# Values stored by column, and three moves in VectorE's order, in the first layer of a two-layer model

## The chip, the core and the metric

The program runs on one core of a Trainium2 chip. The core has five engines that run side by side, each through its own list of instructions in order: TensorE (PE in the rows; its weight loads are PEld), VectorE (DVE), ScalarE (ACT), GpSimd (POOL) and SyncE (SP), which issues the transfers. Engines wait for each other through semaphores. The metric is the device time of one execution in microseconds (us), lower is better.

## The reference, cut to what matters

Input x is 4 x 1024 tokens of 128 numbers. Two layers follow each other; each adds an attention part and a feed-forward part to x. Only the first layer's attention is touched by the change:

```python
x = L0_attn_x                                  # (4, 1024, 128)
xn = _layernorm(x)
qkv = jnp.einsum('bnm,fm->bnf', xn, Wqkv)      # 384 columns
qkv = qkv.reshape(b, n, 16, -1)                # 16 heads of 24: 8 q, 8 k, 8 v
q, k, v = qkv[..., :8], qkv[..., 8:16], qkv[..., 16:24]
scores = jnp.einsum('bnhd,bngd->bnhg', q, k) / 8.0   # heads against heads, inside one token
attn = softmax(scores)
out = jnp.einsum('bnhg,bngd->bnhd', attn, v)
x = x + out.reshape(b, n, 128) @ Wproj.T + bproj + fp4_ffn(xn)
...
xn = _layernorm(x)                             # second layer: delta-rule attention,
x = x + deltanet(xn) + moe(xn)                 # and 16 experts, 4 of them per token
```

The attention of the first layer runs over the 16 heads of one token, not over tokens. `fp4_ffn` is a gated feed-forward net whose inputs and weights are rounded to a grid of 4-bit numbers, with one scale for 16 neighbours ("quantization").

## The kernel before, in words

A token lies on a partition, so 128 tokens make a tile; the 4096 tokens are 32 tiles, in eight groups of four. The first part of the program (the functions `..._layer0`) loops over g = 0 to 8. In pass g it works on two groups at once: the first layer of group g, and, for group m = g - 1, the second layer's router and its 16 experts, which need no more than the normalized new x of that group. Pass 0 has no experts; pass 8 has only experts. The second part, the delta-rule attention of layer 1, starts when all of this is done, and the change does not touch it.

VectorE's order in a pass is written out by hand in the loop at the end of `vector_layer0`. For each of the four tiles `scores(g, i)` multiplies q of every head with k of every head (one instruction of 16 x 16 x 8 = 2048 products per partition, line 630) and adds up runs of 8 (line 633). Between these stand `router_logits(m)` (from line 653, it needs TensorE's product of line 562) and `router_combine(m)` (from line 662, it needs ScalarE's exponential of line 403). Then come the row maxima (708, 709), gate times up (714), the moments of the next group's x (596 to 601), the quantization of `hid` (244 to 255; its end lets TensorE turn `hid`), the next group's normalized x (604, 605), the sums of the softmax (724, 725), and four times `values(g, i)`: 2048 products of a probability with a value (643) and sums over runs of 16 (645). After line 731 the attention is ready and TensorE may turn it. VectorE then quantizes the next group's xn in two pieces: six instructions before x_new, three after its moments. x_new (740) waits for the output product of line 510; its moments, and then, after a square root on ScalarE (381), its normalization (604, 605 again) end the pass. TensorE turns this xn2 at the head of the next pass.

The 384 columns of `qkv` lie in memory as the weights have them: head by head, 8 q, 8 k, 8 v. So in the score product both operands are read in runs of 8 neighbours. In the value product the probabilities are read in runs of 16 neighbours, but the inner index of the values is the head, and two heads' values lie 24 numbers (96 bytes) apart:

```python
x_v = qkv[:, g % 2, i, :].rearrange("p (g c) -> p c g", c=3 * DH0)[:, 2 * DH0:3 * DH0, :][:, None, :, :]
```

TensorE's and ScalarE's orders are fixed too: a loop over the 17 expert steps e, with the first layer's pieces tied to certain steps (`PE_PIECES`, `ACT_PIECES`): hid turned at steps 7 to 10, attention at 12, xq (the quantized xn of the next group) at 16. The weights of `wqkvT` are turned once by TensorE at the start and copied by ScalarE (`copy_weights`, line 299). GpSimd adds up the experts' outputs (line 280).

Of the kernel before, what the change touches and what calls it, by code (L numbers as in the profile page):

```python
# [7 lines left out]
ALU = mybir.AluOpType  # L8
ACT = mybir.ActivationFunctionType
# [6 lines left out]
def build_program(  # L16
# [7 lines left out]
    B, T, D = x.shape  # L24
# [5 lines left out]
    DH0 = D // HEADS0  # L30
# [21 lines left out]
    with ExitStack() as ctx:  # L52
# [3 lines left out]
        def sem(name):  # L56
            return ctx.enter_context(nc.semaphore(name))
# [15 lines left out]
        def sb0(name, shape, dt=F32):  # L73
            return layer0.enter_context(nc.sbuf_tensor(name, shape, dt))
# [11 lines left out]
        wqkvT = sb0("wqkvT", [P, 3 * D])  # L86
# [26 lines left out]
        qkv = sb0("qkv", [P, 2, GT, 3 * D])  # L113
# [34 lines left out]
        s_tp = sem("weights_turned")  # L148
        s_tc = sem("weights_turned_copied")
# [36 lines left out]
        TP, BANK_A, BANK_B = banks[0], banks[1], banks[2]  # L186
# [11 lines left out]
        def nth_var2(g):  # L198
            return min(2 * g + 3, 2 * NG)
# [30 lines left out]
        def quantize(eng, link, nblk, src, dst, outer, part=(0, 9)):  # L230

            n = nblk * BLK
            y, m = qy[:, 0:n], qm[:, 0:n]
            s, r = qs[:, 0:nblk], qr[:, 0:nblk]

            def blocks(v):
                return v.rearrange("p (o b k) -> p o b k", o=outer, k=BLK)

            def per_block(v):
                v = v.rearrange("p (o b) -> p o b", o=outer)  # L240
                return v[:, :, :, None].to_broadcast([P, outer, nblk // outer, BLK])

            if part[0] == 0:
                link(eng.tensor_reduce(s.rearrange("p (o b) -> p o b", o=outer), src, AX_X, ALU.max,
                                       apply_absolute_value=True))
                link(eng.tensor_scalar(s, s, 1.0 / 6.0, 1e-12, ALU.mult, ALU.max))
                link(eng.reciprocal(r, s))
                link(eng.tensor_tensor(blocks(y), src, per_block(r), ALU.mult))

                link(eng.tensor_scalar(m.bitcast(I32), y.bitcast(I32), 0x7F800000, None, ALU.bitwise_and))  # L250
                link(eng.tensor_scalar(m, m, 1.0, MAGIC, ALU.max, ALU.mult))
            if part[1] == 9:
                link(eng.scalar_tensor_tensor(out=y, in0=y, scalar=BELOW, in1=m, op0=ALU.mult, op1=ALU.add))
                link(eng.tensor_tensor(y, y, m, ALU.subtract))
                return eng.tensor_tensor(dst, blocks(y), per_block(s), ALU.mult)
# [38 lines left out]
        def scalar_layer0(act):  # L294
            a = nc.scalar

            def copy_weights(dst, n, src):
                act.wait_ge(s_tp, n + 1)
                a.activation(dst, src, ACT.Copy).then_inc(s_tc, 1)

            copy_weights(wqkvT[:], 0, TP[:, 0:3 * D])
            copy_weights(wprojT[:], 1, TP[:, 0:D])
            copy_weights(b1_t[:], 2, TP[:, 0:UNITS])
            copy_weights(wgT[:], 3, TP[:, 0:FP])
# [275 lines left out]
        def vector_layer0(dve):  # L580
# [3 lines left out]
            def link(ins):  # L584
                chain[0] += 1
                ins.then_inc(s_chain, 1)
                dve.wait_ge(s_chain, chain[0])
# [19 lines left out]
            def moments1(g):  # L607
                if g:
                    dve.wait_ge(s_txn, 2 * g - 1)
                moments(X[:, group(g), :], sum1, xn1, scale1, s_var)  # L610

            def normalized1(g):
                dve.wait_ge(s_std, nth_var1(g))
                normalized(xn1, scale1, s_xn)
                dve.wait_ge(s_xn, 2 * g + 1)

            def quantize_xn(g, part):
                if part[1] == 9 and g:
                    dve.wait_ge(s_txn, 2 * g)
                done = quantize(v, link, GTOK // BLK, xn1[:].rearrange("p i (b k) -> p i b k", k=BLK),  # L620
                                xq[:].rearrange("p i (b k) -> p i b k", k=BLK), GT, part)
                if part[1] == 9:
                    done.then_inc(s_xn, 1)

            full = [P, HEADS0, HEADS0, DH0]

            def scores(g, i):
                dve.wait_ge(s_qkvc, g * GT + i + 1)
                heads = qkv[:, g % 2, i, :].rearrange("p (h c) -> p h c", c=3 * DH0)
                link(v.tensor_tensor(prod[:, i % 2, :].rearrange("p (h g d) -> p h g d", h=HEADS0, d=DH0),  # L630
                                     heads[:, :, None, 0:DH0].to_broadcast(full),
                                     heads[:, None, :, DH0:2 * DH0].to_broadcast(full), ALU.mult))
                red = v.tensor_reduce(score[:, i, :], prod[:, i % 2, :].rearrange("p (n d) -> p n d", d=DH0), AX_X, ALU.add)
                if i == GT - 1:
                    link(red)
# [2 lines left out]

            def values(g, i):
                p = score[:, i, :].rearrange("p (h g) -> p h g", h=HEADS0)[:, :, None, :]  # L640
                x_v = qkv[:, g % 2, i, :].rearrange("p (g c) -> p c g", c=3 * DH0)[:, 2 * DH0:3 * DH0, :][:, None, :, :]
                wide = [P, HEADS0, DH0, HEADS0]
                link(v.tensor_tensor(prod[:, i % 2, :].rearrange("p (h d g) -> p h d g", h=HEADS0, d=DH0),  # L643
                                     p.to_broadcast(wide), x_v.to_broadcast(wide), ALU.mult))
                red = v.tensor_reduce(attn[:, i, :], prod[:, i % 2, :].rearrange("p (n g) -> p n g", g=HEADS0), AX_X, ALU.add)  # L645
                if i == GT - 1:
                    link(red)
# [47 lines left out]
            for g in range(NG + 1):  # L695
                l0, nxt, m = g < NG, g + 1 < NG, g - 1
                if l0:
                    scores(g, 0)
                if m >= 0:
                    router_logits(m)  # L700
                if l0:
                    scores(g, 1)
                if m >= 0:
                    router_combine(m)
                if l0:
                    scores(g, 2)
                    scores(g, 3)
                    link(v.tensor_reduce(smax[:], rows, AX_X, ALU.max))
                    v.tensor_tensor(rows, rows, smax[:, :, None].to_broadcast([P, GT * HEADS0, HEADS0]), ALU.subtract)\
                     .then_inc(s_score, 1)  # L710
                    dve.wait_ge(s_silu, g + 1)
                    if g:
                        dve.wait_ge(s_thid, g * GT)
                    link(v.tensor_tensor(hid[:, :, 0:FF], gated[:], up[:], ALU.mult))
                if nxt:
                    moments1(g + 1)
                if l0:
                    hb = hid[:, :, 0:FF].rearrange("p i (b k) -> p i b k", k=BLK)
                    quantize(v, link, GT * FF // BLK, hb, hb, GT).then_inc(s_hq, 1)
                if nxt:  # L720
                    normalized1(g + 1)
                if l0:
                    dve.wait_ge(s_prob, g + 1)
                    link(v.tensor_reduce(sden[:], rows, AX_X, ALU.add))
                    v.reciprocal(sden[:], sden[:])
                    if g:
                        dve.wait_ge(s_tat, g)
                    for i in range(GT):
                        values(g, i)
                    ao = attn[:].rearrange("p i (h d) -> p (i h) d", d=DH0)  # L730
                    v.tensor_tensor(ao, ao, sden[:, :, None].to_broadcast([P, GT * HEADS0, DH0]), ALU.mult).then_inc(s_attn, 1)
                if nxt:
                    quantize_xn(g + 1, (0, 6))
                if l0:
                    dve.wait_ge(s_out0, g + 1)
                    dve.wait_ge(s_xplus, g + 1)
                    if g:
                        dve.wait_ge(s_xkept, g)
                        dve.wait_ge(s_tx2, 2 * g - 1)
                    v.tensor_tensor(x_new[:], x_plus[:], BANK_A[:, :].rearrange("p (i d) -> p i d", d=D), ALU.add).then_inc(s_xnew, 1)  # L740
                    dve.wait_ge(s_xnew, g + 1)
                    moments(x_new[:], sum2, xn2, scale2, s_var)
                if nxt:
                    quantize_xn(g + 1, (6, 9))
                if l0:
                    dve.wait_ge(s_std, nth_var2(g))
                    normalized(xn2, scale2, s_xn2)
# [1290 lines left out]
```

## Time and profile before

| what | value |
|---|---|
| median of 3 runs | 2847.59 us (2838.71 to 2857.29) |
| profiled execution, its own time | 2842.73 us |
| span of its profile | 2841.1 us |
| TensorE busy | 2111.6 us, 74% of the span |
| VectorE busy | 1827.9 us, 64% |
| ScalarE busy | 1541.1 us, 54% |
| GpSimd busy | 1063.1 us, 37% |
| first part of the program (both layers' work on the nine passes) | ends at about 912 us |

The profile gives, for each engine, when it worked and what ended its idle time. A share of the whole span is a mean over two parts with different limits, so the rows further down are from the first part: its passes 1 to 7 look alike, and pass 5 (TensorE turns the attention of group 4 at 520.52 us and that of group 5 at 622.92 us) stands for them.

### The profile page before, as it was taken

How to read it: one execution, taken by the hardware profiler on the slowest of the kernel's cores; microseconds unless marked ns; L12 is line 12 of the kernel's file. 1: busy time of each engine (PE TensorE's matmuls, PEld its weight loads, DVE VectorE, ACT ScalarE, POOL GpSimd, SP SyncE). 2: the span in 40 equal slices, each digit the busy share in tenths (PEclk: the TensorE clock that was granted, in tenths of full speed). 3: DMA queues.
4: the chain of work that ended last, by engine and by line, in shares of the span. 5: the costliest groups of instructions: out<-in, count | busy, mean ns of one | idle time of the engine just before them, and what ended most of it. 6: DMA issues, size and time to landing. Idle time of an engine off the chain costs nothing.

```text
span 2841.1 us, 56860 instructions
## 1 busy us (share of the span) xinstructions
PE 2111.6 (74%) x19725; PEld 1702.3 (60%) x19725; DVE 1827.9 (64%) x2822; ACT 1541.1 (54%) x3075; POOL 1063.1 (37%) x1408
## 2 busy tenths in 40 slices
PE   3378777777777356888887887887887887887782
PEld 1255555555555244777776776776776776776672
DVE  6897898888761255666676666676665666665331
ACT  2166556657546355565665565666665665664220
POOL 0033343433433023543551552652551652562410
PEclk9799989989989557788888888898888897888765
DMA  3000000000001545665665665666576676765422
GB/s 102 0 1 1 1 1 1 1 1 1 1 1 38 123 100 134 162 155 154 175 169 139 163 162 143 165 163 159 157 160 149 159 168 151 164 154 144 106 67 68
DMA packets 664214, 288.63 MB, mean 102 GB/s; under 512 B 220898, under 2 KB 648882, under 8 KB 663858
## 3 DMA queue, kind: packets, MB, share of 16 engines
q1 hardware_dynamic: 663858, 284.33, 41.2%
q8 instruction: 169, 2.77, 0.4%
q14 instruction: 187, 1.53, 0.2%
HBM read 141.66 MB, written 142.65 MB: 100 GB/s over the span
## 4 chain that ended last, share of the span: by engine, by line
PE 29%; DVE 22%; issue 11%; DMA 11%; ACT 10%; SPq 9%; POOL 6%; POOLq 0%; ACTq 0%; DVEq 0%
DVE prod L643 6%; DMA corner<-dinv_d 5%; PE psum L1520 5%; PE psum L1570 4%; POOL blocks_x L1235 3%; DVE attn L645 3%; POOL block_prod L1233 3%; PE psum L499 2%; PE psum L480 2%; PE psum L1567 2%; PE psum L471 2%; DMA dinv_d<-blocks_l 2%; SPq L1133 2%; PE psum L1596 2%; DMA worst_d<-worst 1%
## 5 line engine op out<-in xcount | busy, mean ns | idle before, releaser
L280 POOL TENSOR_TENSOR moe_sum<-moe_sum,weighted 128x512 f32<-128x512 f32 x128 | 258.1, 2016 | 493.9 <-ACT weighted L355 491.6
L499 PEld LDWEIGHTS psum<-w_all,hidden 128*128 128x128 f32 x2048 | 253.4, 195 | 76.4 <-issue 75.4
L480 PE MATMUL psum<-xn2T,w_all 128*128 128x512 f32 x512 | 265.5, 632 | 37.4 <-ACT hidden L339 37.4
L499 PE MATMUL psum<-w_all,hidden 128*128 128x128 f32 x2048 | 254.7, 279 | 15.4 <-ACT hidden L339 15.4
L1235 POOL TENSOR_TENSOR blocks_x<-blocks_x,block_prod 128x30 f32<-128x30 f32 (+14 forms) x480 | 248.9, 519 | 39.7 <-POOL block_prod L1233 2.4
L1253 POOL TENSOR_TENSOR rhs<-k_tok,neg_gamma 128x512 f32<-128x512 f32 x64 | 67.8, 1059 | 483.4 <-PE psum L1570 483.0
L1233 POOL TENSOR_TENSOR block_prod<-blocks_l,blocks_x 128x30 f32<-128x30 f32 (+14 forms) x480 | 226.1, 471 | 36.4
L339 ACT ACTIVATE hidden<-psum,b_t 128x512 f32<-128x512 f32 x256 | 173.0, 691 | 67.3 <-PE psum L480 66.4
L1520 PE MATMUL psum<-xn2T,w_kq 128*128 128x262 f32 x448 | 174.4, 556 | 35.8 <-DVE pmat L1935 35.8
L1570 PE MATMUL psum<-rhs,inv_t 128*128 128x64 f32 x1024 | 195.7, 374 | 0.0
L1570 PEld LDWEIGHTS psum<-rhs,inv_t 128*128 128x128 f32 x1024 | 195.3, 292 | 0.0
L355 ACT ACTIVATE weighted<-psum,combine 128x128 f32<-128x128 f32 x480 | 136.9, 368 | 104.9 <-PE psum L499 104.9
L1799 DVE TENSOR_REDUCE u_bound<-u_tok 128x64 f32<-128x512 f32 x64 | 43.9, 686 | 216.1 <-ACT u_tok L1393 216.1
L1808 DVE SCALAR_TENSOR_TENSOR k_cols<-psum,conv_kq,k_cols 128x512 f32<-128x512 f32 x192 | 143.6, 748 | 48.1 <-ACT k_cols L1398 44.2
L1466 ACT ACTIVATE decay<-decay,bias_s 128x128 f32<-128x128 f32 x512 | 156.4, 388 | 31.8 <-DVE bias_s L1892 29.1
L643 DVE TENSOR_TENSOR prod<-score,qkv 128x2048 f32<-128x2048 f32 x32 | 173.1, 5409 | 0.0
L1556 PE MATMUL psum<-corner,lower_b 32*32 32x32 f32 x2048 | 52.2, 206 | 159.8 <-DMA corner<-dinv_d 154.3
L1393 ACT ACTIVATE u_tok<-psum 128x512 f32<-128x512 f32 x64 | 38.2, 597 | 237.9 <-PE psum L1570 237.9
L480 PEld LDWEIGHTS psum<-xn2T,w_all 128*128 128x128 f32 x512 | 94.7, 204 | 112.7 <-issue 52.8
L1808 DVE SCALAR_TENSOR_TENSOR v_cols<-psum,conv_vg,v_cols 128x512 f32<-128x512 f32 x192 | 143.1, 745 | 26.3 <-ACT v_cols L1428 24.0
L1520 PEld LDWEIGHTS psum<-xn2T,w_kq 128*128 128x128 f32 x448 | 122.1, 286 | 63.3 <-DVE pmat L1935 37.5
L1556 PEld LDWEIGHTS psum<-corner,lower_b 32*32 32x32 f32 x2048 | 46.3, 121 | 173.7 <-issue 173.7
(258 smaller groups left out, 5217.7 us busy)
## 6 DMA issues: line engine op xcount, KB each, us to landing
decay<-g_d SPq DMA_DIRECT2D x65, 512.0 KB, 8.9
lower_d<-lower SPq DMA_DIRECT2D x64, 512.0 KB, 3.9
lower_b<-lower_d SPq DMA_DIRECT2D x64, 512.0 KB, 5.6
y_in<-y_d SPq DMA_DIRECT2D x73, 256.0 KB, 3.3
q_cols_d<-q_cols SPq DMA_DIRECT2D x64, 256.0 KB, 5.5
k_rows_d<-k_tok SPq DMA_DIRECT2D x64, 256.0 KB, 3.3
gamma<-gamma_d SPq DMA_DIRECT2D x128, 128.0 KB, 4.5
v_gate_d<-gate SPq DMA_DIRECT2D x64, 256.0 KB, 5.8
```

Of the source, the lines that this page charges most:

```text
L280: g_.tensor_tensor(moe_sum[:], moe_sum[:], weighted[:, n % 2], ALU.add).then_inc(s_acc, 1)
L339: a.activation(hidden[:, e % 3, k, :], H1_BANKS[u % 3][:, :], ACT.Gelu, bias=b1_t[:, u:u + 1]).then_inc(s_hg, 1)
L355: last = a.activation(dst[:, i, :], src[:, i * P:(i + 1) * P], ACT.Copy, scale=combine[:, m % 2, i, e:e + 1])
L480: t_.matmul(H1_BANKS[u % 3][:, :], w1_all[:, e, k * P:(k + 1) * P], xn2T[:, m * GTOK:(m + 1) * GTOK], start=True, stop=True).then_inc(s_h1, 1)
L499: last = t_.matmul(bank[:, i * P:(i + 1) * P], hidden[:, e % 3, k, i * P:(i + 1) * P], w2_all[:, e * HT + k, :], start=(k == 0), stop=(k = ...
L643: link(v.tensor_tensor(prod[:, i % 2, :].rearrange("p (h d g) -> p h d g", h=HEADS0, d=DH0), p.to_broadcast(wide), x_v.to_broadcast(wide), ...
L1233: then(g.tensor_tensor(prod, blocks_l[:, j, j + 1:BL][:, :, None].to_broadcast([P, m, j]), blocks_x[:, j, 0:j][:, None, :].to_broadcast([P ...
L1235: then(g.tensor_tensor(blocks_x[:, j + 1:BL, 0:j], blocks_x[:, j + 1:BL, 0:j], prod, ALU.subtract))
L1466: last = x.activation(decay[:, s % 2, i, :], decay[:, s % 2, i, :], ACT.Exp, bias=bias_s[:, i:i + 1])
L1520: last = t_.matmul(extended(bank_pair)[:, 2 * j:2 * j + 2, :], w, x_s[:, 2 * j:2 * j + 2, s * P - HALO:(s + 1) * P], start=True, stop=True)
L1570: last = t_.matmul(P7[:, col(HP * b + h, DH)], inv_t[:, sl, h * B + b, :], rhs[:, sl, h, b, 0, :], start=False, stop=(b == B - 1 and h == ...
L1808: v.scalar_tensor_tensor(out=dst, in0=extended(bank_pair)[:, :, k:k + P], scalar=at, in1=dst, op0=ALU.mult, op1=ALU.add).then_inc(chain if ...
```

## The change

Two things change. First, the columns of `wqkvT` are put in another order when ScalarE copies them (three instructions in place of one): all q, head by head; all k, head by head; and all v by column, with the 16 heads side by side. Nothing is added for this in the loop; `qkv` comes out of the product in the new order, and the three places that read it say so. The value product's inner index now walks over 16 neighbours.

Second, VectorE's order: `scores` is split into products and sums. The product of tile 0 of the next group moves to the end of the pass before, between the moments of x_new and its normalization. Tile 1's product and sum come ahead of `router_logits`, and tile 2's ahead of `router_combine`. The three last instructions of xn's quantization move ahead of x_new.

```diff
-            copy_weights(wqkvT[:], 0, TP[:, 0:3 * D])
+            act.wait_ge(s_tp, 1)
+            by_head = TP[:, 0:3 * D].rearrange("p (h c) -> p h c", c=3 * DH0)
+            for k in range(2):
+                a.activation(wqkvT[:, k * D:(k + 1) * D].rearrange("p (h d) -> p h d", d=DH0),
+                             by_head[:, :, k * DH0:(k + 1) * DH0], ACT.Copy)
+            a.activation(wqkvT[:, 2 * D:3 * D].rearrange("p (d h) -> p h d", d=DH0),
+                         by_head[:, :, 2 * DH0:3 * DH0], ACT.Copy).then_inc(s_tc, 1)
...
-            def scores(g, i):
+            def score_products(g, i):
                 dve.wait_ge(s_qkvc, g * GT + i + 1)
-                heads = qkv[:, g % 2, i, :].rearrange("p (h c) -> p h c", c=3 * DH0)
+                q_h, k_h = (qkv[:, g % 2, i, n * D:(n + 1) * D].rearrange("p (h d) -> p h d", d=DH0) for n in range(2))
                 link(v.tensor_tensor(prod[:, i % 2, :].rearrange("p (h g d) -> p h g d", h=HEADS0, d=DH0),
-                                     heads[:, :, None, 0:DH0].to_broadcast(full),
-                                     heads[:, None, :, DH0:2 * DH0].to_broadcast(full), ALU.mult))
+                                     q_h[:, :, None, :].to_broadcast(full), k_h[:, None, :, :].to_broadcast(full), ALU.mult))
+
+            def score_sums(i):
...
-                x_v = qkv[:, g % 2, i, :].rearrange("p (g c) -> p c g", c=3 * DH0)[:, 2 * DH0:3 * DH0, :][:, None, :, :]
+                x_v = qkv[:, g % 2, i, 2 * D:3 * D].rearrange("p (d g) -> p d g", d=DH0)[:, None, :, :]
...
                 if l0:
-                    scores(g, 0)
+                    if g == 0:
+                        score_products(g, 0)
+                    score_sums(0)
+                    score_products(g, 1)
+                    score_sums(1)
                 if m >= 0:
                     router_logits(m)
                 if l0:
-                    scores(g, 1)
+                    score_products(g, 2)
+                    score_sums(2)
                 if m >= 0:
                     router_combine(m)
                 if l0:
-                    scores(g, 2)
-                    scores(g, 3)
+                    score_products(g, 3)
+                    score_sums(3)
...
                 if nxt:
-                    quantize_xn(g + 1, (0, 6))
+                    quantize_xn(g + 1, (0, 9))
...
                 if nxt:
-                    quantize_xn(g + 1, (6, 9))
+                    score_products(g + 1, 0)
```

VectorE, the end of a pass from x_new on, in the kernel before (sum2, scale2 and xn2 belong to x_new; qy, qm and xq to the next group's quantization):

```order
L740 TENSOR_TENSOR x_new<-x_plus,psum 128x512
L596 TENSOR_REDUCE sum2<-x_new 128x4
L597 TENSOR_SCALAR sum2<-sum2 128x4
L598 TENSOR_TENSOR xn2<-x_new,sum2 128x512
L599 TENSOR_TENSOR square<-xn2 128x512
L600 TENSOR_REDUCE scale2<-square 128x4
L601 TENSOR_SCALAR scale2<-scale2 128x4
L253 SCALAR_TENSOR_TENSOR qy<-qy,qm 128x512
L254 TENSOR_TENSOR qy<-qy,qm 128x512
L255 TENSOR_TENSOR xq<-qy,qs 128x512
L604 RECIPROCAL scale2<-scale2 128x4
L605 TENSOR_TENSOR xn2<-xn2,scale2 128x512
```

The same place in the changed kernel, where line numbers are 6 to 12 higher:

```order
L253 SCALAR_TENSOR_TENSOR qy<-qy,qm 128x512
L254 TENSOR_TENSOR qy<-qy,qm 128x512
L255 TENSOR_TENSOR xq<-qy,qs 128x512
L752 TENSOR_TENSOR x_new<-x_plus,psum 128x512
L602 TENSOR_REDUCE sum2<-x_new 128x4
L603 TENSOR_SCALAR sum2<-sum2 128x4
L604 TENSOR_TENSOR xn2<-x_new,sum2 128x512
L605 TENSOR_TENSOR square<-xn2 128x512
L606 TENSOR_REDUCE scale2<-square 128x4
L607 TENSOR_SCALAR scale2<-scale2 128x4
L636 TENSOR_TENSOR prod<-qkv 128x2048
L610 RECIPROCAL scale2<-scale2 128x4
```

The three quantization instructions moved ahead of x_new; in their place, where VectorE needs ScalarE's square root next, stands the next group's first product.

VectorE, the head of a pass up to the start of `router_combine`, in the kernel before:

```order
L630 TENSOR_TENSOR prod<-qkv 128x2048
L633 TENSOR_REDUCE score<-prod 128x256
L653 TENSOR_TENSOR logits<-psum,rb_bc 128x64
L654 TENSOR_TENSOR gates<-psum,rb_bc 128x128
L656 TENSOR_REDUCE row_max<-logits 128x4
L657 TENSOR_TENSOR logits<-logits,row_max 128x64
L630 TENSOR_TENSOR prod<-qkv 128x2048
L633 TENSOR_REDUCE score<-prod 128x256
L662 TENSOR_REDUCE row_tot<-logits 128x4
```

And in the changed kernel:

```order
L640 TENSOR_REDUCE score<-prod 128x256
L636 TENSOR_TENSOR prod<-qkv 128x2048
L640 TENSOR_REDUCE score<-prod 128x256
L660 TENSOR_TENSOR logits<-psum,rb_bc 128x64
L661 TENSOR_TENSOR gates<-psum,rb_bc 128x128
L663 TENSOR_REDUCE row_max<-logits 128x4
L664 TENSOR_TENSOR logits<-logits,row_max 128x64
L636 TENSOR_TENSOR prod<-qkv 128x2048
L640 TENSOR_REDUCE score<-prod 128x256
L669 TENSOR_REDUCE row_tot<-logits 128x4
```

When `router_combine` starts, three tiles' scores are done in place of two, so one product and one sum, not two of each, stand between it and the row maxima.

## Rows read from the trace of the kernel before

**Rows 1.** The page: span, and part 1 (busy us, share of the span, instructions)
```profile
span 2841.1 us, 56860 instructions
PE 2111.6 (74%) x19725; PEld 1702.3 (60%) x19725; DVE 1827.9 (64%) x2822; ACT 1541.1 (54%) x3075; POOL 1063.1 (37%) x1408
```

**Rows 2.** Windows: stretch, length, busy us of PE, PEld, DVE, ACT, POOL, clock, DMA
```profile
520.50:622.90 102.40, 77.77 (x424) 55.70 (x424) 87.63 (x80) 61.76 (x131) 40.32 (x19) 0.92 0.00 1
930.00:2841.00 1911.00, 1455.08 (x16308) 1238.75 (x16306) 1113.00 (x2172) 1037.18 (x2013) 759.74 (x1241) 0.80 0.60 146
```

**Rows 3.** Chain of waits in pass 5: start us, us, what
```profile
520.52 1.12 PE psum L421 x4
...
586.01 2.57 DVE hid L255
```

**Rows 4.** Timeline of PE, pass 5: start, us, line, tile, [idle before <-releaser]
```profile
542.65 0.63 PE L421 MATMUL psum<-ident,xn 128*128 128x128 f32 x4 [0.29 <-ACT xqT L319]
...
588.63 0.90 PE L421 MATMUL psum<-ident,hid 128*128 128x128 f32 x3 [5.46 <-DVE hid L255]
...
622.92 1.12 PE L421 MATMUL psum<-ident,attn 128*128 128x128 f32 x4 [9.64 <-DVE attn L731]
```

**Rows 5.** Groups of instructions: count, busy us, mean ns, idle before
```profile
L643 DVE TENSOR_TENSOR prod<-score,qkv 128x2048 f32<-128x2048 f32 x32 | 173.1, 5409 | 0.0
L630 DVE TENSOR_TENSOR prod<-qkv 128x2048 f32<-128x2048 f32 x32 | 75.5, 2361 | 0.0
```

**Rows 6.** Timeline of DVE, pass 5
```profile
536.92 0.69 DVE L605 TENSOR_TENSOR xn<-xn,scale 128x512 f32<-128x512 f32 x1
...
545.33 0.23 DVE L653 TENSOR_TENSOR logits<-psum,rb_bc 128x64 f32<-128x64 f32 x1 [3.19 <-PE psum L562]
...
554.57 0.22 DVE L662 TENSOR_REDUCE row_tot<-logits 128x4 f32<-128x64 f32 x1 [3.37 <-ACT logits L403]
...
558.36 2.28 DVE L630 TENSOR_TENSOR prod<-qkv 128x2048 f32<-128x2048 f32 x1
...
562.88 2.28 DVE L630 TENSOR_TENSOR prod<-qkv 128x2048 f32<-128x2048 f32 x1
...
591.15 5.17 DVE L643 TENSOR_TENSOR prod<-score,qkv 128x2048 f32<-128x2048 f32 x1
...
606.06 6.25 DVE L643 TENSOR_TENSOR prod<-score,qkv 128x2048 f32<-128x2048 f32 x1
...
622.17 0.69 DVE L731 TENSOR_TENSOR attn<-attn,sden 128x512 f32<-128x512 f32 x1
```

**Rows 7.** Windows in pass 5 (columns as in Rows 2): after two waits, and between
```profile
588.60:592.30 3.70, 3.67 (x7) 1.97 (x8) 3.60 (x5) 1.18 (x2) 0.00 (x0) 0.54 0.00 0
592.40:613.00 20.60, 19.22 (x116) 14.39 (x114) 20.50 (x6) 13.49 (x32) 9.29 (x4) 1.00 0.00 1
...
520.52:524.10 3.58, 3.58 (x9) 2.22 (x10) 2.62 (x6) 1.09 (x2) 0.00 (x0) 0.55 0.02 5
```

**Rows 8.** Timeline of POOL, pass 5
```profile
614.53 6.41 POOL L280 TENSOR_TENSOR moe_sum<-moe_sum,weighted 128x512 f32<-128x512 f32 x1 [1.08 <-ACT weighted L355]
```

**Rows 9.** Timeline of PE at the start, and in passes 0, 1, 6 and 7
```profile
28.69 0.90 PE L421 MATMUL psum<-ident,w_rows 128*128 128x128 f32 x3 [10.34 <-DVE w_rows L255]
...
114.35 1.12 PE L421 MATMUL psum<-ident,attn 128*128 128x128 f32 x4 [22.56 <-DVE attn L731]
...
180.17 0.90 PE L421 MATMUL psum<-ident,hid 128*128 128x128 f32 x3 [4.16 <-DVE hid L255]
...
213.67 1.11 PE L421 MATMUL psum<-ident,attn 128*128 128x128 f32 x4 [7.75 <-DVE attn L731]
...
725.32 1.12 PE L421 MATMUL psum<-ident,attn 128*128 128x128 f32 x4 [9.64 <-DVE attn L731]
...
789.43 0.55 PE L421 MATMUL psum<-ident,hid 128*128 128x128 f32 x3 [2.98 <-DVE hid L255]
...
822.14 1.11 PE L421 MATMUL psum<-ident,attn 128*128 128x128 f32 x4 [11.98 <-DVE attn L731]
```

## The prediction, on record before the changed kernel ran

> **What bounds the kernel now.** I read the page first, then the busy time by stretch, then the chain of waits of one pass, then TensorE's timeline for what it waits for, and VectorE's for what that is made of.
>
> The page shows no engine that is full: TensorE 74%, VectorE 64% [rows 1]. The stretches show why: two parts with different limits. From 930 us on the program is the second layer's attention, which the change leaves alone; it takes 1911 us and moves as a block [rows 2]. In the first part, one pass takes 102.4 us and VectorE is busy for 87.6 of them, TensorE for 77.8 [rows 2].
>
> The chain of waits in pass 5 goes through TensorE, VectorE and back. TensorE turns the attention of one group at 520.52 us, the chain reaches VectorE's quantization of hid, which ends at 586.01 + 2.57 = 588.58 [rows 3], and TensorE, which waited 5.46 us for that, turns hid at 588.63. It works until 613.28, then waits 9.64 us for the attention, and the next pass starts at 622.92 [rows 4]. Call the start of a pass T. Three legs make up the 102.4 us:
> - T to 34.05: TensorE and ScalarE (experts, output product, next group's gate and up products, router), until VectorE can start router_combine at 554.57, after a wait for ScalarE [rows 6].
> - 34.05 to 68.06: VectorE alone sets the pace, until hid is quantized.
> - 68.1 to 102.4: VectorE's four value products and sums (591.15 to 622.17, 31.0 us [rows 6]). TensorE needs 613.28 - 588.63 = 24.65 us for its own work here.
>
> **The value product.** It takes 5.17 us undisturbed [rows 6] and 5.41 in the mean; the score product, with as many products out of the same two buffers, takes 2.36 in the mean [rows 5]. Both read two operands, both re-read each of them by broadcast, both write one run of 2048. What differs is the inner step: the score product reads runs of 8 neighbours in both, the value product reads its values 24 numbers apart. After the change it reads runs of 16. The bounds of the new price are the row that it has now, 5.2, and the nearest row, 2.3; I take the nearest, since it differs only in the length of the run. A product and its sum then take 562.88 - 558.36 = 4.52 us [rows 6], so four take 18.1 in place of 31.0: 12.9 us less. Of these, 1 us is a collision: one product took 6.25 us [rows 6]. In return a GpSimd addition begun inside a value product stays open for 6.41 us, past the product's end [rows 8]; shorter products block it for less.
>
> Here a rule of the Trainium skill speaks for less. The page "Vector Engine (DVE) Microarchitecture Reference", section "Measured stream behaviour on trn2", lists 2.50 ns per column where both sources, or the destination alone, step by 24 words, but 1.73 where one source alone hops. Here one source alone steps, and 1.73 x 2048 gives an estimate of 3.54 us. By that, 5.17 - 3.54 = 1.63 us of the row is not the step and would stay, and the sum would be about 2761. The row's 5.17 us is 2.52 ns per element, the page's figure for two sources, so the trace does not agree with the page on this form.
>
> **The order.** At the end of a pass, xn2's normalization starts at 536.92 and ends at 537.61 [rows 6], and TensorE turns xn2 only at 542.65, held back by ScalarE and not by VectorE [rows 4]. The product that takes the place of three quantization instructions there (2.3 us for 2.1) has that 5 us as its cover. The three instructions now stand ahead of x_new, where VectorE has time: after the change its attention is ready before TensorE asks for it (below), and x_new waits for the output product anyway. Were that cover gone, they would cost their 2.1 us.
>
> At the head of the next pass there is one more sum, product and sum before router_logits: 537.61 + 2.26 + 4.52 = 544.4, still ahead of 545.33, when TensorE's logits come [rows 6]. So router_logits is not late, and its 3.19 us of waiting is filled. The third tile's pair goes into the 3.37 us before router_combine [rows 6], with the product gained earlier. The second leg loses one pair: 4.52 us.
>
> **TensorE's clock.** After each of the two waits its granted clock is 0.54 to 0.55 for some 3.6 us, the lower level, 1.2 GHz; between, it is 1.00, 2.4 GHz [rows 7]. The work of 3.67 us at 0.54 takes 2.0 at full clock, that of 3.58 at 0.55 takes 2.0: 1.7 and 1.6 us come back where the waits go.
>
> **The sum for one pass**, from T:
> - leg 1: 34.05 - 1.6 = 32.45
> - leg 2: 34.0 - 4.5 = 29.5, so hid is ready at 61.95. TensorE gets there at 588.63 - 5.46 - 520.52 - 1.6 = 61.05: it waits 0.9 in place of 5.46.
> - leg 3: TensorE 24.65 - 1.7 = 22.95, so it would turn the attention at 84.9. VectorE: 2.57 to the first value product, 18.1, and 0.75 for the last multiplication, together 21.4: 83.4. TensorE is last, by 1.5 us.
>
> A pass takes 84.9 in place of 102.4: 17.5 us less. The gain ends where TensorE becomes the limit.
>
> **All passes** [rows 9]:
> - Pass 0 has no experts, TensorE waits 22.56 us for VectorE; the scores are hidden behind gate and up. Gain: 4 x (7.5 - 4.52) = 11.9.
> - Pass 1 ends with waits of 4.16 and 7.75 us. VectorE gains 4.5 and 12.9, so both go, and one dip of the clock: 13.6.
> - Passes 2 to 6 run from 213.67 to 725.32, 102.3 each: 5 x 17.5 = 87.5.
> - Pass 7: 2.98 + 11.98 of waiting, and 1.6 + 1.7 of low clock: 18.3; VectorE's 4.5 + 12.9, and the 1.6 that it starts earlier, just cover this.
> - Behind it one dip less: 1.6.
> - The two added copies at the start lie ahead of 10.34 us in which TensorE waits for VectorE: nothing. Without that cover, under 1 us.
>
> The sum is 132.9. The profiled execution took 2842.73 us, 4.9 below the median of 2847.59, and the sum is made against it: 2709.8, so **2710**.
>
> **Rivals.**
> - *Half of the excess stays* (the probability row, re-read for every column, costs part of it). A product takes 3.7; VectorE needs 27.3 in leg 3 and is last at 89.25, TensorE waits and its clock dips again, 90.85: 11.5 less per pass. With 6 for pass 0 and 11.5 for passes 1 and 7 that is 87: **2756**. For it, the skill's figure above; against it, the score product, whose operands are re-read alike, at 2.3 us. 10%.
> - *The value product keeps its price*, as something else sets it. Only leg 2's 4.5 us come back, in seven passes: 31, **2811**. 5%.
> - *Slower: TensorE's clock does not hold.* Some 50 us of TensorE's work lie on legs 1 and 3 (58.7 us less its waits for ScalarE). If work without pauses were granted 0.54, as after the waits now, a pass would grow by 50 x (1/0.54 - 1) = 43 to 128 us, 25 more than now; over seven passes **3020**. It decides from a mean clock of 50 / (50 + 17.5) = 0.74 down. Against it: 1.00 over 20.6 us in which TensorE was busy for 19.2 [rows 7]. 3%.
> - *Nothing gained*, because a wait that I have not seen takes the place of both: 2%.
>
> **How the numbers follow.** The forecast has 80%. Around it: if VectorE and GpSimd collide once more per pass, TensorE's 1.5 us of lead in leg 3 are used up and leg 2 grows, by up to 2 us in each of seven passes: 2724. Downwards, TensorE's last 0.9 us of waiting (6 in all), longer dips in passes 1 and 7 than I took (3), and the spread of the runs, some 9 us to either side, together with the 3 to 4 us by which its waits for ScalarE may shift: 2689. I put the low end at 2684; the high end takes in the first rival, 2756. Less than 1% (28 us) is about what a measurement of this kernel cannot tell from no change. The value product at its old price is just beyond that. Faster by over 1%: 0.94; within 1%: 0.03; slower by over 1%: 0.03.
>
> **What would show it.** Right: the value product's group at 2.2 to 2.4 us; the pass at 84 to 87 us from one turning of the attention to the next; TensorE's wait for the attention gone or under 2 us, the one for hid under 2; its clock at 1.00 through the pass; router_logits still released by TensorE and router_combine by ScalarE. Wrong: a value product above 3; router_logits late, so that ScalarE's exponential waits for VectorE; or new waits of ScalarE for GpSimd's additions.

## The result, and the profile after

The changed kernel took 2733.43 us in the median (2726.87 to 2743.06, 4 runs) against 2847.42 before: ratio 0.9601, 95% interval 0.9558 to 0.9645. A second comparison gave 0.9594 (0.9567 to 0.9621). That is inside the predicted range and 23 us above the predicted 2710: 114 us were gained, where the sum had 133.

The first two lines of the page after, to be held against [rows 1]:

```profile
span 2734.0 us, 56869 instructions
PE 2120.0 (78%) x19725; PEld 1717.0 (63%) x19725; DVE 1753.8 (64%) x2822; ACT 1539.7 (56%) x3077; POOL 996.1 (36%) x1408
```

VectorE lost 74 us of busy time and the program 107 us of span. TensorE's busy time stayed nearly the same (2111.6 before, 2120.0 after), so what went was time in which TensorE waited. The two products, which answer to [rows 5] (columns: count, busy us, mean ns, idle before):

```profile
L636 DVE TENSOR_TENSOR prod<-qkv 128x2048 f32<-128x2048 f32 x32 | 82.9, 2591 | 0.0
L650 DVE TENSOR_TENSOR prod<-score,qkv 128x2048 f32<-128x2048 f32 x32 | 78.4, 2450 | 0.0
```

The value product (now line 650) fell from 5.41 to 2.45 us in the mean, to the price of the score product. The median of the 32 value products is 2.28. The means are higher because some products overlap work of GpSimd: those that do not took 2.23 to 2.29 us, those that do up to 3.40. GpSimd gained too, as the prediction said it would; its additions of the experts' outputs took 2.02 us in the mean before, and now:

```profile
L280 POOL TENSOR_TENSOR moe_sum<-moe_sum,weighted 128x512 f32<-128x512 f32 x128 | 192.2, 1501 | 446.9 <-ACT weighted L361 444.7
```

TensorE's timeline from one turning of the attention (445.02) over the next (530.57) to the one after that (619.02), its longer waits, to be held against [rows 4]:

```profile
445.02 0.60 PE L427 MATMUL psum<-ident,attn 128*128 128x128 f32 x4
...
461.73 2.02 PE L505 MATMUL psum<-w_all,hidden 128*128 128x128 f32 x16 [2.20 <-ACT hidden L345]
...
482.44 1.12 PE L486 MATMUL psum<-xn2T,w_all 128*128 128x512 f32 x2 [2.80 <-ACT hidden L345]
...
505.06 1.13 PE L486 MATMUL psum<-xn2T,w_all 128*128 128x512 f32 x2 [2.76 <-ACT hidden L345]
...
507.80 0.49 PE L427 MATMUL psum<-ident,hid 128*128 128x128 f32 x3
...
530.57 0.60 PE L427 MATMUL psum<-ident,attn 128*128 128x128 f32 x4
...
547.28 2.57 PE L505 MATMUL psum<-w_all,hidden 128*128 128x128 f32 x16 [2.20 <-ACT hidden L345]
...
596.07 0.67 PE L427 MATMUL psum<-ident,hid 128*128 128x128 f32 x3 [0.22 <-DVE hid L255]
...
619.02 0.60 PE L427 MATMUL psum<-ident,attn 128*128 128x128 f32 x4
```

The waits for VectorE are gone: none before the attention (9.64 before), none or 0.22 us before hid (5.46). What is left are three waits of 2.2 to 2.8 us for ScalarE and two short ones (0.29 and 1.38 us), which stood there before too. One pass takes 85.55 us and the next 88.45. The difference is in the clock. Windows (stretch, length, busy us of PE, PEld, DVE, ACT, POOL, clock, DMA) of two whole passes, of the stretches at the lower clock in them, and of the last leg of the first:

```profile
445.00:530.60 85.60, 76.07 (x427) 55.21 (x426) 77.99 (x80) 61.26 (x131) 29.08 (x19) 0.98 0.00 1
530.60:619.00 88.40, 78.94 (x426) 57.63 (x425) 77.81 (x80) 61.60 (x131) 28.22 (x19) 0.94 0.00 1
...
483.74:487.15 3.41, 3.41 (x16) 3.10 (x15) 3.34 (x3) 1.82 (x5) 0.00 (x0) 0.50 0.00 0
548.59:555.42 6.83, 6.83 (x27) 5.53 (x26) 4.24 (x2) 2.83 (x7) 6.27 (x4) 0.50 0.01 2
592.96:596.38 3.42, 3.20 (x17) 2.90 (x16) 3.35 (x4) 2.28 (x6) 1.28 (x1) 0.50 0.00 0
507.80:530.50 22.70, 21.32 (x124) 15.54 (x123) 22.44 (x13) 15.73 (x39) 7.06 (x6) 1.00 0.00 1
```

In the first pass one stretch, behind the wait of 2.80 us, ran at 0.50, the lower level (1.2 GHz): at full clock its 3.41 us of work would have been 1.7, so 1.7 us were lost. In the second pass two stretches, behind the waits of 2.20 and 2.76 us, ran at 0.50 and lost (6.83 + 3.20) x 0.5 = 5.0 us. Without these losses the passes are 83.9 and 83.4 us long, an estimate from these rows. The same three waits stand in both passes, and the clock falls behind one of them in the first and behind the other two in the second; what decides between them is not shown. In the kernel before, the pass looked at had its low stretches only behind the two longer waits for VectorE [rows 7].

VectorE's waits in the first of these passes, to be held against [rows 6]:

```profile
450.78 0.69 DVE L752 TENSOR_TENSOR x_new<-x_plus,psum 128x512 f32<-128x512 f32 x1 [0.48 <-PE psum L516]
459.69 0.18 DVE L610 RECIPROCAL scale<-scale 128x4 f32<-128x4 f32 x1 [1.62 <-ACT scale L387]
468.48 0.23 DVE L660 TENSOR_TENSOR logits<-psum,rb_bc 128x64 f32<-128x64 f32 x1 [1.18 <-PE psum L568]
477.73 0.22 DVE L669 TENSOR_REDUCE row_tot<-logits 128x4 f32<-128x64 f32 x1 [2.38 <-ACT logits L409]
```

In the kernel before, the first of these waits was the longest:

```profile
527.92 0.69 DVE L740 TENSOR_TENSOR x_new<-x_plus,psum 128x512 f32<-128x512 f32 x1 [4.61 <-PE psum L510]
```

router_logits is still released by TensorE, router_combine by ScalarE; the moved work filled time in which VectorE had waited (4.61 us before x_new, now 0.48; 3.19 and 3.37 before the two router steps, now 1.18 and 2.38).

**Where the 107 us of span came from.** GpSimd's last addition to X ends the first part. Its rows before and after:

```profile
910.60 1.26 POOL L284 TENSOR_TENSOR X<-X,moe_sum 128x512 f32<-128x512 f32 x1
```

```profile
785.67 1.26 POOL L284 TENSOR_TENSOR X<-X,moe_sum 128x512 f32<-128x512 f32 x1
```

| part | before, us | after, us | measured | predicted |
|---|---|---|---|---|
| to the attention of group 0 | 114.35 | 102.56 | -11.8 | -11.9 |
| pass 1 | 99.32 | 82.44 | -16.9 | -13.6 |
| passes 2 to 6 | 511.65 | 434.02 | -77.6 | -87.5 |
| pass 7 | 96.82 | 80.70 | -16.1 | -18.3 |
| to the end of the first part | 89.72 | 87.21 | -2.5 | -1.6 |
| second part | 1929.2 | 1947.1 | +17.9 | 0 |

### The profile page after: what moved, and what is told of

Read it like the earlier page. It is cut to its first block, busy times and chain, and to the rows that moved or that the text cites. A ratio compares the mean times of both kernels' runs of the same rounds, so it can differ in the third digit from the quotient of the medians.

```text
span 2734.0 us, 56869 instructions
## 1 busy us (share of the span) xinstructions
PE 2120.0 (78%) x19725; PEld 1717.0 (63%) x19725; DVE 1753.8 (64%) x2822; ACT 1539.7 (56%) x3077; POOL 996.1 (36%) x1408
## 3 DMA queue, kind: packets, MB, share of 16 engines
q14 instruction: 189, 1.54, 0.2%
## 4 chain that ended last, share of the span: by engine, by line
PE 36%; DVE 13%; issue 12%; DMA 11%; ACT 9%; POOL 9%; SPq 8%; POOLq 0%; ACTq 0%; DVEq 0%
PE psum L505 5%; PE psum L1532 5%; PE psum L486 5%; DMA corner<-dinv_d 5%; POOL blocks_x L1247 4%; PE psum L1582 4%; POOL block_prod L1245 4%; PE psum L1579 2%; DMA worst_d<-worst 2%; PE psum L477 2%; PE psum L1680 2%; SPq L1145 2%; PE psum L1608 1%; PE psum L1605 1%; DMA lower_d<-lower 1%
## 5 line engine op out<-in xcount | busy, mean ns | idle before, releaser
L280 POOL TENSOR_TENSOR moe_sum<-moe_sum,weighted 128x512 f32<-128x512 f32 x128 | 192.2, 1501 | 446.9 <-ACT weighted L361 444.7
L505 PEld LDWEIGHTS psum<-w_all,hidden 128*128 128x128 f32 x2048 | 259.1, 199 | 74.5 <-issue 73.0
L486 PE MATMUL psum<-xn2T,w_all 128*128 128x512 f32 x512 | 252.6, 605 | 37.4 <-ACT hidden L345 37.4
L505 PE MATMUL psum<-w_all,hidden 128*128 128x128 f32 x2048 | 261.4, 283 | 15.4 <-ACT hidden L345 15.4
L1820 DVE SCALAR_TENSOR_TENSOR q_cols<-psum,conv_kq,q_cols 128x512 f32<-128x512 f32 x192 | 143.0, 745 | 9.9 <-ACT q_cols L1415 7.9
```

Of the source, the lines that this page charges most:

```text
L280: g_.tensor_tensor(moe_sum[:], moe_sum[:], weighted[:, n % 2], ALU.add).then_inc(s_acc, 1)
L486: t_.matmul(H1_BANKS[u % 3][:, :], w1_all[:, e, k * P:(k + 1) * P], xn2T[:, m * GTOK:(m + 1) * GTOK], start=True, stop=True).then_inc(s_h1, 1)
L505: last = t_.matmul(bank[:, i * P:(i + 1) * P], hidden[:, e % 3, k, i * P:(i + 1) * P], w2_all[:, e * HT + k, :], start=(k == 0), stop=(k = ...
L1820: v.scalar_tensor_tensor(out=dst, in0=extended(bank_pair)[:, :, k:k + P], scalar=at, in1=dst, op0=ALU.mult, op1=ALU.add).then_inc(chain if ...
```

## The experiments

All ratios are to the kernel before on the same chip; lengths of the first part and of single passes come from profiles, one for most kernels. My theory: TensorE limits the passes once VectorE's product is cheap; what is missing in passes 2 to 6 is low clock behind ScalarE's waits; what is missing behind the first part is chance, a point that the runs leave open. The rivals stand in each expectation.

**Only the layout.** VectorE's old order is kept:

```diff
-                    if g == 0:
-                        score_products(g, 0)
-                    score_sums(0)
-                    score_products(g, 1)
-                    score_sums(1)
+                    scores(g, 0)
...
-                    quantize_xn(g + 1, (0, 9))
+                    quantize_xn(g + 1, (0, 6))
...
-                    score_products(g + 1, 0)
+                    quantize_xn(g + 1, (6, 9))
```

> Only the layout, VectorE's old order. Theory (three legs, TensorE the limit once VectorE is fast): leg 2 keeps its 34.0 us, so TensorE still waits some 5.4 us for hid and its clock still drops there; its wait for the attention goes. A pass takes 32.45 + 34.0 + 24.65 = 91.1 us; over all passes about 91 us less than before, 2756, up to 2765 if the clock drops more often, as it did in the changed kernel. Rival: the layout carries the whole gain and the order none: 2733.

Measured: 2740.25 us, ratio 0.9664 (0.9637 to 0.9690). The first part ended at 817.3 us, 94.5 less than before; passes took 88.5 or 92.4 us. TensorE does not wait for the attention in passes 2 to 6, and its timeline has the wait for hid, shorter than the 5.4 us forecast. In two passes:

```profile
532.07 0.90 PE L427 MATMUL psum<-ident,hid 128*128 128x128 f32 x3 [4.06 <-DVE hid L255]
...
622.08 0.55 PE L427 MATMUL psum<-ident,hid 128*128 128x128 f32 x3 [1.61 <-DVE hid L255]
```

The forecast, 2756 to 2765 of 2847.6, is a ratio of 0.968 to 0.971, and the rival's is 0.960: the measured one lies at the edge of the theory, and its interval does not meet that of the changed kernel (0.9567 to 0.9621). The layout carries most of the gain, as the theory said, but not all of it.

**Only the order**, with the old layout: the weights' copy and the three readers of qkv as before, the rest of the change kept.

```diff
-            for k in range(2):
-                a.activation(wqkvT[:, k * D:(k + 1) * D].rearrange("p (h d) -> p h d", d=DH0),
...
+            copy_weights(wqkvT[:], 0, TP[:, 0:3 * D])
...
-                x_v = qkv[:, g % 2, i, 2 * D:3 * D].rearrange("p (d g) -> p d g", d=DH0)[:, None, :, :]
+                x_v = qkv[:, g % 2, i, :].rearrange("p (g c) -> p c g", c=3 * DH0)[:, 2 * DH0:3 * DH0, :][:, None, :, :]
```

> Only VectorE's order, the old layout. Theory: value products stay at 5.2 us, leg 2 loses one product and sum (4.5 us), TensorE's wait for hid goes from 5.46 to 0.9, its wait for the attention grows to about 11 us, since VectorE still ends leg 3: a pass takes 97.9 us, 31 us less over the seven passes, ratio 0.989. With the layout alone at 0.966 the two then add up to slightly more than both together (0.960), as TensorE limits the sum. Rival: the order gives nothing by itself (VectorE's work is the same): ratio 1.00.

Measured: 2819.55 us, ratio 0.9906 (0.9852 to 0.9959); the first part ended at 887.6 us, 24.3 less. TensorE's two waits in the pass that ends at 605.24:

```profile
570.73 0.55 PE L421 MATMUL psum<-ident,hid 128*128 128x128 f32 x3 [1.54 <-DVE hid L255]
...
605.24 1.12 PE L421 MATMUL psum<-ident,attn 128*128 128x128 f32 x4 [11.52 <-DVE attn L738]
```

The ratio forecast, 0.989, is in the interval, and the rival's 1.00 is not. The wait for hid shrank and the wait for the attention grew, as forecast: the order alone moves time from one wait to the other, and leaves 3 us per pass. The two parts do not overlap as I had expected: the first part lost 94.5 and 24.3 us with one of them, 118.8 together, and 120 to 125 with both.

**The order without two of its moves.** The first product and the quantization stand where they stood before; the pairs of product and sum keep their new places.

```diff
-                    if g == 0:
-                        score_products(g, 0)
-                    score_sums(0)
+                    score_products(g, 0)
+                    score_sums(0)
...
-                    quantize_xn(g + 1, (0, 9))
+                    quantize_xn(g + 1, (0, 6))
...
-                    score_products(g + 1, 0)
+                    quantize_xn(g + 1, (6, 9))
```

> The changed kernel, but the next group's first product stands at the head of its pass again and the quantization is in two pieces again; what stays of the order is that tiles 0 and 1 come ahead of router_logits and tile 2 ahead of router_combine. Theory: these two moves lie in cover; router_logits comes some 1 us after TensorE's product in place of before it, and ScalarE's exponential is asked for 6 us later anyway: same as the changed kernel within 3 us. Rival: the late router_logits holds up the chain, 1 to 2 us in each of seven passes: 7 to 14 us slower.

Measured: 2717.55 us, ratio 0.9560 (0.9529 to 0.9590), against 0.9594 (0.9567 to 0.9621) for the changed kernel in the same comparison. The first part took 783.8 us, 786.6 to 791.6 in the four profiles of the changed kernel. The rival falls: nothing got slower. The two moves are worth nothing here; whether they cost a few us, the overlapping intervals do not tell.

**The step.** v lies head by head, so that the inner step of the value product is 8 numbers:

```diff
-            for k in range(2):
+            for k in range(3):
...
-                x_v = qkv[:, g % 2, i, 2 * D:3 * D].rearrange("p (d g) -> p d g", d=DH0)[:, None, :, :]
+                x_v = qkv[:, g % 2, i, 2 * D:3 * D].rearrange("p (g d) -> p d g", d=DH0)[:, None, :, :]
```

> The changed kernel, but v is stored head by head (all q, all k, all v), so that the value product's inner index steps by 8 numbers, 32 bytes, in place of 1 (24 in the kernel before). Theory A: what costs is that neighbours are not adjacent, whatever the step: the product stays at 5.2 us, VectorE is last in leg 3, and the time is that of the order alone, ratio 0.989. Theory B: the price falls with the step: about 3.5 us, VectorE last by some 4 us per pass, ratio 0.967. Theory C: only the head-by-head mixture of q, k and v cost: 2.3 us, ratio 0.960.

Measured: 2777.26 us, ratio 0.9758 (0.9707 to 0.9810). The value product's group, and TensorE's wait for the attention:

```profile
L649 DVE TENSOR_TENSOR prod<-score,qkv 128x2048 f32<-128x2048 f32 x32 | 127.5, 3985 | 0.0
```

```profile
483.43 1.12 PE L426 MATMUL psum<-ident,attn 128*128 128x128 f32 x4 [5.22 <-DVE attn L742]
```

Theory B holds in kind: the price depends on the step. Its size was off (3.5 us and a ratio of 0.967 were forecast). The product takes 3.78 us at least and 3.90 in the median, 1.9 ns per element, between 2.57 at a step of 24 and 1.1 at a step of 1, medians too. The table of the Trainium skill that I set against the row ("Vector Engine (DVE) Microarchitecture Reference", "Measured stream behaviour on trn2": 1.73 ns per column for one source that hops by 4 KiB every element) comes near at 8 and not at 24. Then VectorE is last again, by 5.2 us per pass. That the step matters is shown; why 24 costs more than 8 is open.

**Moments early.** With TensorE waiting for ScalarE alone, the next thing to shorten is ScalarE's work at these waits. In the kernel before, pass 7, which has no square root for a next group, is the one with the shorter wait:

```profile
783.54 1.12 PE L480 MATMUL psum<-xn2T,w_all 128*128 128x512 f32 x2 [1.24 <-ACT hidden L339]
```

So the moments of the group after the next are taken at the end of the pass, and their square root in the visit that x_new needs anyway:

```diff
                 elif name == "std2" and l0:
                     act.wait_ge(s_var, nth_var2(g))
                     a.activation(scale2[:], scale2[:], ACT.Sqrt).then_inc(s_std, 1)
+                    if g + 2 < NG:
+                        std1(g + 2)
...
-                if nxt:
-                    moments1(g + 1)
+                if g == 0:
+                    moments1(1)
...
+                if g + 2 < NG:
+                    moments1(g + 2)
                 if nxt:
                     score_products(g + 1, 0)
```

> The changed kernel, with the moments of the group after the next taken at the end of a pass, between the moments of x_new and the next group's first product, and their square root on ScalarE taken in the same visit as that of x_new. ScalarE loads one table less per pass (1.28 us) and leg 2 loses the moments (4 us). Theory: TensorE is the limit, so leg 2 gives nothing, but TensorE's 2.76 us of waiting for ScalarE at the softmax's exponential shrinks to about 1.3 (1.24 in pass 7 of the kernel before, which has no such root), in six passes: 9 us less, 2724; 6 to 10 more if the clock then drops less often. Rival: the moments delay xn2 by 3.4 us and TensorE turns it late: no gain, or 5 us slower.

Measured: 2706.69 us, ratio 0.9532 (0.9516 to 0.9548). TensorE's wait, and two passes:

```profile
495.52 1.13 PE L488 MATMUL psum<-xn2T,w_all 128*128 128x512 f32 x2 [1.24 <-ACT hidden L345]
```

```profile
435.90:521.04 85.14, 77.33 (x427) 56.31 (x425) 76.91 (x80) 59.87 (x130) 28.86 (x19) 0.96 0.00 1
521.04:603.28 82.24, 74.14 (x426) 53.77 (x425) 78.05 (x80) 59.76 (x130) 28.62 (x19) 1.00 0.00 1
```

The wait is the 1.24 us that was expected, and a pass at clock 1.00 takes 82.2. The gain, 21 us against the changed kernel, is larger than the 9 to 19 us forecast, and the rival (no gain) falls. The first part is 12.6 to 17.5 us shorter (774.1); the rest is no larger than the spread of the part behind it.

**The square root one step later**, behind the group's last GELU, in the kernel with the early moments:

```diff
-                      11: ("qkv2",), 12: ("attn", "qkv3"), 14: ("std2",), 16: ("xq",)}
+                      11: ("qkv2",), 12: ("attn", "qkv3"), 15: ("std2",), 16: ("xq",)}
```

> The variant with the early moments, with ScalarE's visit to the square root one expert step later (15 for 14), behind the group's last GELU, so that the GELU table need not be back before the next pass. Theory: TensorE's 2.2 us of waiting for ScalarE at expert step 14 or 15 go in each of eight passes, xn2 comes some 3 us later but still before TensorE turns it: 15 us less than the 2706.7 of the variant, ratio 0.948. Rival: xn2 is then late, TensorE waits for VectorE at the head of the pass for as long: ratio 0.953 as before.

Measured: 2687.36 us, ratio 0.9457 (0.9411 to 0.9503), the fastest of all. The 2.2 us wait is gone; in its place TensorE waits 1.14 for xq's copy:

```profile
448.79 0.63 PE L429 MATMUL psum<-ident,xn 128*128 128x128 f32 x4 [1.14 <-ACT xqT L325]
465.43 2.07 PE L488 MATMUL psum<-xn2T,w_all 128*128 128x512 f32 x2 [2.81 <-ACT hidden L345]
```

Passes 2 to 6 take 81.9 to 82.1 us each, and the first part ends at 755.3. The forecast, 0.948, is in the interval, and the rival's 0.953 is not: at the head of the pass the rows show no wait of TensorE for VectorE. So TensorE's work and its waits for ScalarE set the length of a pass after the change; that shortening the latter shortens the pass, these two experiments show.

**The part behind the first.** The changed kernel was profiled three more times and the kernel before once more.

> The changed kernel once more, unchanged, to split its time at the end of the first part (GpSimd's last addition to X, 911.87 us before, 786.94 in the first profile after) and the rest (1929.2 before, 1947.1 after). Theory: the first part repeats within 1 us, and the second, which the change does not touch, has a length that varies by chance from run to run, anywhere from 1920 to 1950. Rival: the change makes the second part longer by some 18 us; then it takes 1945 to 1950 again.

> The kernel before once more, for the length of the part behind the first: 1929.2 us in its first profile. In kernels with a changed first part it was 1922.5, 1932.2, 1936.0, 1946.4 and 1947.1. If it varies by chance, it lands anywhere from 1920 to 1950; the first part, 911.9, repeats within 1 us.

> The changed kernel a third time, for the part behind the first: 1947.1 and 1946.4 us in its first two profiles, 1929.2 and 1929.8 in the two of the kernel before, 1922.5 to 1937.1 in six other kernels with the same second part. If the change makes the second part longer, it is 1945 to 1949 once more. If it varies by chance (ten timed runs of the changed kernel lie between 2710.3 and 2743.1 us), it may land anywhere from 1917 to 1950.

> The changed kernel a fourth time, with the same two expectations as the third: 1945 to 1949 us behind the first part again, or anywhere from 1917 to 1950.

| kernel | first part ends, us | second part, us |
|---|---|---|
| before, two profiles | 911.9, 911.2 | 1929.2, 1929.8 |
| changed, four profiles | 786.9, 791.6, 791.2, 786.6 | 1947.1, 1946.4, 1940.0, 1936.8 |
| layout alone | 817.3 | 1922.5 |
| order alone | 887.6 | 1937.1 |
| order without two moves | 783.8 | 1932.2 |
| step of 8 | 847.9 | 1927.2 |
| moments early | 774.1 | 1936.0 |
| root one step later | 755.3 | 1928.7 |

The first part did not repeat within 1 us, as I had said, but within 5, since the clock drops now in one pass and now in another. The second part, the same instructions in all of them, varied from 1922.5 to 1947.1 us. Windows of it, before, after and with the layout alone, in this order:

```profile
911.86:2841.10 1929.24, 1459.16 (x16318) 1241.28 (x16318) 1124.23 (x2179) 1043.68 (x2020) 762.64 (x1246) 0.80 0.60 146
```

```profile
786.93:2734.00 1947.07, 1481.10 (x16318) 1260.74 (x16318) 1126.33 (x2179) 1044.22 (x2020) 762.85 (x1247) 0.79 0.61 144
```

```profile
817.34:2739.80 1922.46, 1455.76 (x16318) 1238.36 (x16318) 1126.42 (x2179) 1043.96 (x2020) 762.69 (x1246) 0.80 0.60 146
```

TensorE's 16318 matmuls are busy for 22 to 25 us longer in the long one, while VectorE's, ScalarE's and GpSimd's work is the same to 2 us: TensorE was on the lower clock for more of it. That a fixed 18 us come with the change is refuted by the fourth profile, 1936.8. But all four lie at or above the top of what the other kernels show (1922.5 to 1937.1), and the timed runs point the same way: the changed kernel gains 112 to 114 us in the median, its first part alone 120 to 125. Whether the change lengthens the second part by some 10 us in the mean, or these draws were high, is open. Nothing was tried that shifts the second part's start alone.

## Why the prediction was right, and where it was off

- **The value product**: taken at the nearest row, 2.3; 2.28 in the median. The first rival, that half of the excess stays, fell: at a step of 1 nothing of it is left. The Trainium skill's figure, used as I used it, would have left 1.6 us; it was measured at a hop of 4 KiB, and I had set it against a step of 24 numbers.
- **The range**: that the result lies in it is in part luck. Its upper end, 2756, was there to take in the first rival, which fell; the terms that I gave for a longer time end at 2724, and 9 us of spread bring that to 2733. What made the time longer was not the collisions that I had named, but two things further down: the clock and the second part.
- **Leg 2, one product and sum less**: right. With the order alone TensorE's wait for hid fell from 5.46 to 1.54, and with both to 0.29 or less in passes 2 to 7.
- **Leg 3, TensorE last**: right. It does not wait for the attention in passes 1 to 6, though VectorE has it ready only 0.7 us ahead where the sum had 1.5, and in pass 7, where I had the two level, VectorE is last by 0.45 us.
- **The covers** of the moved product and quantization held, and these two moves gained nothing. The moved product overlaps GpSimd's work and takes some 3.4 us where it stands now, which is most of why the score product's mean rose from 2.36 to 2.59.
- **TensorE's clock at 1.00 through the pass**: this step failed, and it is the mis-sized term. I gave back the low stretches behind the two waits that vanish, and assumed that the three waits for ScalarE, 2.2 to 2.8 us long, go on without one. Passes then ran at 0.94 to 0.98, three of the passes 2 to 6 lost about 1.7 us and two about 5.0, and together they came 9.9 us short of the 87.5. At full clock the pass is 83.4 to 83.9 us by the estimate above, a little under the 84.9 of the sum.
- **Passes 0, 1, 7 and the end**: within 0.1, 3.3, 2.2 and 0.9 us. Pass 1 gained more because its clock rose further than the one dip that I had given back (1.7 us): TensorE's busy time in it fell by 6.3 us. Pass 7 gained less by its 0.45 us of waiting and one stretch at the lower clock, worth 1.7. Pass 1 before and after:

```profile
114.35:213.67 99.32, 72.44 (x343) 51.06 (x343) 86.53 (x80) 52.34 (x108) 25.78 (x13) 0.84 0.00 1
```

```profile
102.56:185.00 82.44, 66.11 (x343) 47.36 (x344) 76.09 (x80) 51.05 (x104) 17.27 (x12) 0.96 0.00 1
```

- **The second part moves as a block**: its length was 17.9 us more in the first profile, the largest error of the sum. Its spread was in the range as 9 us to either side; the profiles show 1922.5 to 1947.1. Why it is longer in the changed kernel stays open.
- **The clock rival** (it does not hold under work without pauses) had the right engine and the wrong cause: in the last leg, 21.3 us of work in 22.7, the clock is 1.00. It falls behind waits.

## What to carry to other kernels

When a two-operand product costs more than a sister of the same size, compare their innermost steps, and lay the data out once, in the weights, so that the inner index walks over neighbours. Cut the loop into legs by who is waited for, work out for each leg the engine that comes next, and the gain ends there; then look at what that engine waits for, here three visits of ScalarE to other tables, where two further changes were worth another 1.5% in all. And where waits are shortened rather than removed, price the clock behind those that stay.

## What the runs showed of the hardware

- A VectorE product of 2048 elements, with one source stepping by 1, 8 or 24 fp32 numbers and the other in runs of 16: 2.28, 3.90 and 5.26 us in the median.
- Behind the same wait of 2.2 or 2.8 us TensorE's granted clock falls to 0.50, the lower level, in one pass and stays at 1.00 in the next.
- ScalarE's square root starts 1.29 us after its table load begins, and the next GELU 1.30 us after its own. In the changed kernel:

```profile
458.09 1.28 ACT L387 ACT_TABLE_LOAD   x1
459.38 0.20 ACT L387 ACTIVATE scale<-scale 128x4 f32<-128x4 f32 x1
459.60 1.28 ACT L345 ACT_TABLE_LOAD   x1
460.90 0.69 ACT L345 ACTIVATE hidden<-psum,b_t 128x512 f32<-128x512 f32 x1
```

The Trainium skill ("ScalarE: Activation LUTs", "What ACT_TABLE_LOAD costs") gives some 1.28 us for the load and 1.38 more for a drain; the trace agrees on the load and shows no drain behind it.
